# A ring slot of the attention's gathers freed at another step, and the steps of the packed tables in the next block of the setup

## The chip, the cores and the metric

The kernel runs on one core of a Trainium2 chip. The metric is device microseconds of one execution, lower is better. The core has five engines that run their own instruction streams and wait for each other by semaphores: PE (TensorE, matmuls), DVE (VectorE), ACT (ScalarE), POOL (GpSimd) and SP (SyncE, here for transfers alone). Blocks of code end in a barrier of all engines.

## The reference, cut to what matters

A graph of 3125 nodes with 64 features and 103125 edges goes through four layers: a first attention over edge lengths, three rounds of means over neighbours, an attention with eight heads, and a sum over edges. After each layer the input is added and the rows are normalised. The change lies in the attention with eight heads (and in the setup ahead of everything); what it computes is

```python
i, j = (edge_index[0], edge_index[1])
Q = (x @ WQ + bQ).reshape(num_nodes, HEADS, d_k)
K = (x @ WK + bK).reshape(num_nodes, HEADS, d_k)
V = (x @ WV + bV).reshape(num_nodes, HEADS, d_k)
query = Q[j]
key = K[i]
value = V[i]
...
scores = jnp.sum(query * key, axis=-1) / math.sqrt(d_k) + bias
alpha = graph_softmax(scores, j, num_nodes)
weighted = (alpha[..., None] * value).reshape(-1, DIM)
attn_out = jax.ops.segment_sum(weighted, j, num_segments=num_nodes)
```

Edges are sorted by their destination `j`; the sources `i` are random, so the rows of K and V have to be gathered.

## The kernel before, in words

The nodes are 25 windows of 128, the edges 806 tiles of 128. Three tiles are a group. For each window the attention visits the groups that hold edges into it, four to a pass; there are 77 passes, 308 visits and 269 groups, since most windows share a group with the window before: the group at the border is kept and visited again at the start of the next window, and passes are filled up with further visits of the kept group that match nothing. So 1, 2 or 4 visits at the start of a window need no gather, and the windows are some 12 visits long.

The function is `attend`. One visit goes through the engines like this:

- POOL gathers (line 2183, three indirect transfers of 128 rows, 64 of K and 64 of V each) into `rows`, a ring of four slots in the arena. Before a gather it tells DVE that the group two before it has landed (`tell_landed`, `s_landed`), and then waits until the slot is free (line 2207). That a slot is free it sees from `s_half`, the count of visits whose sums PE has done, against the number of the visit that used the slot last (with `again`, the visits without a gather so far, and `passed * more` at a border).
- DVE, in `scores`, waits for `s_landed`, copies the next indices (2270), multiplies keys by queries (2272), adds the bias (2275) and reduces to scores (2278); in `match` it makes the one-hot matrix of the group two visits on (2260, three instructions); in `weigh` it multiplies the values by the weights (2287) and counts that on `s_m`. After `weigh` nothing reads the slot of `rows`.
- ACT takes the exponential of the scores (2343), and copies PE's turned one-hots (2332).
- PE turns the one-hots (2365), fetches the queries by them (2374) and adds the weighted values and the edges' attributes to `acc` (2395, counted on `s_half`). It reads `values` and `into`, not `rows`.
- SP loads the bias (2236) and the attributes (2241).

At the start of a window DVE, ACT, PE and SP read its borders from the packed tables `runs`, a small integer tensor that the setup makes.

`s_half` and `s_m` both start at 4, so that the waits of the first four visits are met:

```python
dve.sem_inc(s_m, 4)
...
pe.sem_inc(s_half, 4)
```

The setup is in two blocks, "strips" and the one behind it. In the first, lines 615 to 758, DVE works out in a chain of small steps where windows begin and end; the last ones (720 to 758) make `runs`, which the attention alone reads. Then come a barrier and a second block, in which SP loads weights and the node features (798 to 804) while DVE waits for them (`dve.wait_ge(s_ld, 96)`, line 810) ahead of its first products (812).

Of the kernel before, what the change touches and what calls it, by code (L numbers as in the profile page):

```python
# [8 lines left out]
I32 = mybir.dt.int32  # L9
# [205 lines left out]
def build(nc, a, out):  # L215
    with Phase(nc, "all") as whole:
# [298 lines left out]
        with Phase(nc, "first") as first:  # L515
# [15 lines left out]
            with Borrowed(nc, "setup", flat) as ph:  # L531
                x_in = ph.sb("x_in", [P, NW, F])
                lens = ph.sb("lens", [P, TT])
                with Borrowed(nc, "strips", flat, ph.at) as pt:
# [17 lines left out]
                    win = pt.sb("win", [P, 8, NW])  # L552
# [5 lines left out]
                    win_i = pt.sb("win_i", [P, 3, NW], I32)  # L558
                    ends_g = pt.sb("ends_g", [P, 2, NW])
                    ends_i = pt.sb("ends_i", [P, 2, NW], I32)  # L560
                    before_g = pt.sb("before_g", [P, NW])
                    again_g = pt.sb("again_g", [P, 2, NW])
                    fresh = pt.sb("fresh", [P, 4, NW])
                    run_f = pt.sb("run_f", [P, 6, NW + 2])
                    run_i = pt.sb("run_i", [P, 6, NW + 2], I32)
# [9 lines left out]
                    with nc.Block() as block:  # L575
# [38 lines left out]
                        def _(dve):  # L614
# [105 lines left out]
                            step(dve.tensor_copy(ends_g[:, 0, :], win[:, 0, :]))  # L720
                            step(dve.scalar_tensor_tensor(ends_g[:, 1, :], win[:, 1, :], -1.0, win[:, 0, :], ALU.add, ALU.add))
                            step(dve.tensor_scalar(ends_g[:, :, :], ends_g[:, :, :], float(THIRD), None, ALU.mult))
                            step(dve.tensor_copy(ends_i[:, :, :], ends_g[:, :, :]))
                            step(dve.tensor_scalar(ends_i[:, :, :], ends_i[:, :, :], THIRD_BIT, None, ALU.logical_shift_right))
                            step(dve.tensor_copy(ends_g[:, :, :], ends_i[:, :, :]))
                            g_lo, g_hi = ends_g[:, 0, :], ends_g[:, 1, :]
                            step(dve.tensor_scalar(g_hi, g_hi, float(RUN - 1), None, ALU.max))
                            step(dve.scalar_tensor_tensor(g_lo, g_hi, float(1 - RUN), g_lo, ALU.add, ALU.min))
                            step(dve.memset(before_g[:, 0:1], float(-GROUPS)))
                            step(dve.tensor_copy(before_g[:, 1:NW], ends_g[:, 1, 0:NW - 1]))  # L730
                            step(dve.tensor_tensor(again_g[:, 0, :], g_hi, before_g[:, :], ALU.subtract))
                            step(dve.tensor_tensor(again_g[:, 1, :], g_lo, before_g[:, :], ALU.is_equal))
                            reused = again_g[:, 0, :]
                            step(dve.scalar_tensor_tensor(reused, again_g[:, 0, :], float(RUN), again_g[:, 1, :], ALU.is_ge, ALU.mult))
                            step(dve.tensor_tensor(g_lo, g_lo, reused, ALU.add))
                            first_new, new, passes, others = g_lo, fresh[:, 0, :], fresh[:, 1, :], fresh[:, 2, :]
                            step(dve.scalar_tensor_tensor(new, g_hi, 1.0, first_new, ALU.add, ALU.subtract))
                            step(dve.scalar_tensor_tensor(passes, new, float(RUN - 1), reused, ALU.add, ALU.add))
                            step(dve.tensor_copy(ends_i[:, 0, :], passes))
                            step(dve.tensor_scalar(ends_i[:, 0, :], ends_i[:, 0, :], 2, None, ALU.logical_shift_right))  # L740
                            step(dve.tensor_copy(passes, ends_i[:, 0, :]))
                            step(dve.scalar_tensor_tensor(others, passes, float(RUN), new, ALU.mult, ALU.subtract))
                            step(dve.memset(run_f[:, :, :], 0.0))
                            step(dve.memset(run_f[:, 1, NW:NW + 2], float(FRONT)))
                            step(dve.memset(run_f[:, 2, NW + 1:NW + 2], float((1 << RUN_BIT) - 1)))
                            step(dve.memset(fresh[:, 3, :], 1.0))
                            ones_w = fresh[:, 3, :]
                            step(dve.tensor_tensor_scan(run_f[:, 3, 0:NW], ones_w, passes, 0.0, ALU.mult, ALU.add))
                            step(dve.tensor_copy(run_f[:, 0, 1:NW + 1], run_f[:, 3, 0:NW]))
                            step(dve.tensor_scalar(run_f[:, 1, 0:NW], g_hi, float(G), float(FRONT + G), ALU.mult, ALU.add))  # L750
                            step(dve.scalar_tensor_tensor(run_f[:, 1, 0:NW], passes, float(-FRONT), run_f[:, 1, 0:NW], ALU.mult, ALU.add))
                            step(dve.tensor_scalar(run_f[:, 4, 0:NW], first_new, float(G), None, ALU.mult))
                            step(dve.tensor_tensor_scan(run_f[:, 2, 1:NW + 1], ones_w, new, 0.0, ALU.mult, ALU.add))
# [1942 lines left out]
```

## Time and profile before

| what | us |
|---|---|
| median of 3 runs | 2940.53 (2938.42 to 2942.13) |
| profiled execution, its own time | 2940.61 |
| profiled execution, span from the first to the last instruction | 2938.9 |
| of it the setup's two blocks, to the first product of the second | 0 to 77.4 |
| of it the attention, from its first gather to its last | 1703 to 2825 |

The times are those of the whole program; the span is what the trace covers. In rows of the timeline the first number is the start in us from the span's start, the second the time from there to the end of the last of the merged instructions, then engine, line, operation, what is written from what, and how many were merged; in brackets stands how long the engine was idle before, and what ended that.

### The profile page before, as it was taken

The page shows a single profiled execution, that of the slowest core. Times are in us where ns is not written, and L with a number is a line of the kernel's source. Part 1 is how long each engine was busy: PE and PEld are TensorE (multiplying, and loading weights), DVE is VectorE, ACT ScalarE, POOL GpSimd, SP SyncE. Part 2 cuts the span into 40 slices and gives each one's busy share as a digit, 9 for nine tenths or more (in the row PEclk, how much of TensorE's full clock was granted, in tenths as well). Part 3 has the DMA queues.
Part 4 walks back from the last instruction along what each step waited for, and adds up shares of the span by engine and source line. Part 5 has one row for each costly group of instructions (what it writes and reads, how often), then busy time and mean ns, then how long its engine had stood idle before and what let it go on. Part 6 is the DMA issues. An engine that isn't in the chain of part 4 may idle for free. (4 is left out here: it accounts for less than half of the span.)

```text
span 2938.9 us, 67436 instructions
## 1 busy us (share of the span) xinstructions
PE 2184.7 (74%) x14142; PEld 1668.4 (57%) x14143; DVE 1898.8 (65%) x7116; ACT 664.5 (23%) x1204; POOL 1729.3 (59%) x1777
## 2 busy tenths in 40 slices
PE   0288989889898888886799757666666666666658
PEld 0155555555555555555699646555555565555547
DVE  7577777777777777756556646555555555555555
ACT  0323332323333232331000112111121121111210
POOL 0277777777777777750001166677766777777622
PEclk6599999999999999995799656555555555555558
DMA  1244554545455454552100123333333333333320
GB/s 33 69 124 130 143 142 129 143 128 143 130 142 141 131 142 128 142 113 60 31 1 2 34 64 77 76 81 80 78 78 77 83 80 78 82 78 78 77 46 12
DMA packets 433015, 264.84 MB, mean 90 GB/s; under 512 B 342821, under 2 KB 384660, under 8 KB 432948
## 3 DMA queue, kind: packets, MB, share of 16 engines
q0 software_dynamic: 68544, 171.40, 22.8%
q1 hardware_dynamic: 294418, 50.75, 9.1%
q10 hardware_dynamic: 69986, 41.88, 4.8%
q8 instruction: 32, 0.52, 0.1%
q14 instruction: 35, 0.29, 0.0%
HBM read 227.37 MB, written 15.97 MB: 83 GB/s over the span
## 5 line engine op out<-in xcount | busy, mean ns | idle before, releaser
L941 POOL DMA_INDIRECT edges_rows<-table,edges_idx x888 | 879.3, 990 | 303.3 <-issue 215.8
L2183 POOL DMA_INDIRECT all_arena<-table_kv,edges_idx x810 | 786.4, 971 | 337.5 <-issue 223.7
L1119 PE MATMUL edges_radial_ps<-edges_rows,edges_into_w 128*128 x1776 | 462.0, 396 | 101.2 <-SPq L958 74.8
L2395 PE MATMUL edges_acc<-edges_values,edges_into 128*128 128x136 f32 x1848 | 484.9, 429 | 7.4 <-DMA edges_values<-in_edge_attr 6.2
L1028 DVE TENSOR_SCALAR edges_cell<-first_ramp,first_strip_key,first_key 128x400 bf16<-128x400 f16 x1184 | 451.7, 381 | 0.0
L1119 PEld LDWEIGHTS edges_radial_ps<-edges_rows,edges_into_w 128*128 128x128 f32 x1776 | 319.3, 190 | 229.2 <-issue 188.9
L2365 PE MATMUL edges_t_ps<-all_ident,edges_into 128*128 128x128 bf16 x930 | 148.4, 293 | 374.3 <-DVE edges_into L2260 373.5
L2395 PEld LDWEIGHTS edges_acc<-edges_values,edges_into 128*128 128x128 f32 x1848 | 403.6, 307 | 26.9 <-DVE edges_values L2287 11.7
L1027 DVE TENSOR_SCALAR edges_low<-first_places,first_src_low 128x128 bf16<-128x128 bf16 x1184 | 337.2, 285 | 0.0
L2270 DVE COPY edges_idx<-all_arena x308 | 58.8, 191 | 414.9 <-POOLq L2188 272.8
L2365 PEld LDWEIGHTS edges_t_ps<-all_ident,edges_into 128*128 128x128 bf16 x930 | 72.9, 122 | 413.5 <-DVE edges_into L2260 400.5
L1033 DVE TENSOR_SCALAR edges_into_w<-first_nodes,first_dst_f,first_weight 128x128 f32<-128x128 f32 x888 | 282.5, 372 | 0.0
L2260 DVE TENSOR_SCALAR edges_into<-edges_nodes,edges_starts,all_arena 128x128 f32<-128x128 f32 x930 | 268.6, 355 | 0.1
L1114 PE MATMUL edges_cells_ps<-edges_cell,edges_low 128*128 128x400 bf16 x1184 | 251.2, 335 | 21.0 <-DVE edges_cell L1028 9.1
L1089 PE MATMUL edges_tan_ps<-all_arena 128*128 128x393 bf16 x1300 | 230.4, 333 | 0.0
L2332 ACT COPY edges_into_t<-edges_t_ps 128x384 bf16<-128x384 bf16 x310 | 148.2, 478 | 349.5 <-PE edges_t_ps L2365 344.0
L1185 ACT ACT_TABLE_LOAD x50 | 64.2, 1283 | 720.5 <-PE edges_radial_ps L1119 720.5
L2374 PEld LDWEIGHTS edges_q_ps<-attention_q,edges_into_t 128*128 128x128 bf16 x2781 | 192.8, 128 | 29.4 <-issue 7.4
L2374 PE MATMUL edges_q_ps<-attention_q,edges_into_t 128*128 (+1 forms) x2781 | 205.1, 235 | 0.0
L2343 ACT ACTIVATE edges_values<-edges_score 128x24 f32<-128x24 f32 x308 | 68.6, 223 | 528.5 <-DVE edges_score L2278 520.6
L1114 PEld LDWEIGHTS edges_cells_ps<-edges_cell,edges_low 128*128 128x128 bf16 x1184 | 101.6, 98 | 150.9 <-DVE edges_cell L1028 92.2
L1089 PEld LDWEIGHTS edges_tan_ps<-all_arena 128*128 128x128 fp8e4 x1300 | 128.9, 102 | 86.6 <-issue 2.5
(392 smaller groups left out, 2489.4 us busy)
## 6 DMA issues: line engine op xcount, KB each, us to landing
edges_values<-in_edge_attr SPq DMA_DIRECT2D x924, 32.0 KB
all_arena<-all_arena ACTq DMA_DIRECT2D x50, 400.0 KB
edges_rows<-table,edges_idx POOLq DMA_INDIRECT x888
all_arena<-in_edge_attr ACTq DMA_DIRECT2D x51, 256.0 KB, 3.8
all_arena<-table_kv,edges_idx POOLq DMA_INDIRECT x810
edges_bias<-bias_kept SPq DMA_DIRECT2D x308, 12.0 KB
bias_kept<-edges_bias_out ACTq DMA_DIRECT2D x52, 64.0 KB
radial<-edges_radial_out ACTq DMA_DIRECT2D x25, 130.0 KB
```

Source lines behind the costliest of these rows:

```text
L941: pool.indirect_dma_start(rows[:, n, :], None, table0, bass.IndirectOffsetOnAxis(ap=idx[:, n:n + 1], axis=0)).then_inc(s_rows[g], 16)
L1027: dve.tensor_scalar(low[:, h, q, :], places[:, :], src_low[:, bass.ds(tile[q], 1)], None, ALU.is_equal)
L1028: last = dve.tensor_scalar(cell[:, h, q, :], ramp[:, :], strip_key[:, q:q + 1], key[:, bass.ds(tile[q], 1)], ALU.add, ALU.is_equal)
L1033: last = dve.tensor_scalar(into_w[:, h, j, :], nodes[:, :], dst_f[:, bass.ds(t, 1)], weight[:, bass.ds(t, 1)], ALU.is_equal, ALU.mult)
L1089: last = nc.tensor.matmul(tan_ps[:, 0:3 * TAN], last_count[:, c, :], parts0[:, side * NW + c, :, :].rearrange("p k f -> p (k f)"), start=( ...
L1114: nc.tensor.matmul(cells_ps[:, q, 0:KEY], low[:, h, q, :], cell[:, h, q, :], start=False, stop=True, skip_group_check=True)
L1119: last = nc.tensor.matmul(radial_ps[:, 0:ROW0], into_w[:, h, j, :], rows[:, bass.ds(slot + h * G + j, 1), :].squeeze(1), start=False, stop ...
L2183: pool.indirect_dma_start(rows[:, n, :], None, table_kv, bass.IndirectOffsetOnAxis(ap=idx[:, n:n + 1], axis=0)).then_inc(s_rows[g], 16)
L2260: last = dve.tensor_scalar(into[:, g, j, :], nodes[:, :], starts[:, bass.ds(w, 1)], dst_f[:, bass.ds(base + (g % 2) * G + j, 1)], ALU.add, ...
L2365: last = nc.tensor.transpose(t_ps[:, g % 2, j * P:(j + 1) * P], halves_of[:, g, j, :, 1], ident16[:, :])
L2374: last = nc.tensor.matmul(q_ps[:, h, j * F:(j + 1) * F], into_t[:, h, j, :], q3[:, bass.ds(w, 1), n, :].squeeze(1), start=(n == 0), stop=( ...
L2395: last = nc.tensor.matmul(acc[:, 0:2 * F + H2], into[:, g, j, :], values[:, h, j, :], start=False, stop=True, skip_group_check=True)
```

## The change

It has two parts. First, POOL's wait for a free slot is on `s_m` instead of `s_half`, with the same number: the slot is free when DVE has weighed the values of its last visit, not when PE has summed them. Second, the 35 steps that make `runs` stand at the head of DVE's work in the second setup block, ahead of its wait for the loads, instead of at the end of the first; the small tensors they use (`win`, `ends_g`, `run_f` and others) are borrowed for both blocks instead of the first.

```diff
@@ attend, gpsimd @@
                                     passed = is_less(pool, there, 4 * i + n - 2)
-                                    pool.wait_ge(s_half, 4 * i + n + 1 + again + passed * more)
+                                    pool.wait_ge(s_m, 4 * i + n + 1 + again + passed * more)
                                     pool.sem_inc(s_seen, 1)
                                     gather(n % RUN)
@@ setup @@
                 lens = ph.sb("lens", [P, TT])
+                win = ph.sb("win", [P, 8, NW])
...
+                run_i = ph.sb("run_i", [P, 6, NW + 2], I32)
                 with Borrowed(nc, "strips", flat, ph.at) as pt:
...
-                    win = pt.sb("win", [P, 8, NW])
...
-                    run_i = pt.sb("run_i", [P, 6, NW + 2], I32)
...
                             step(dve.tensor_copy(visits[0:1, 1, :], win_i[0:1, 1, :]))
 
-                            step(dve.tensor_copy(ends_g[:, 0, :], win[:, 0, :]))
...
-                            step(dve.tensor_tensor(runs[0:1, :, :], run_i[0:1, 0:3, :], run_i[0:1, 3:6, :], ALU.bitwise_or))
...
                     @block.vector
                     def _(dve):
                         step = Chain(dve, s_ch)
+                        step(dve.tensor_copy(ends_g[:, 0, :], win[:, 0, :]))
...
+                        step(dve.tensor_tensor(runs[0:1, :, :], run_i[0:1, 0:3, :], run_i[0:1, 3:6, :], ALU.bitwise_or))
                         dve.wait_ge(s_ld, 96)
```

The order of POOL's instructions in the attention's loop, from the loop's register work to its first group, before. The names in brackets are those under which a semaphore was first made: `edges0_s_attr_ps` is here `s_rows[0]`, and `l0_s_turned_ps` is `s_half`.

```order
L272 ISA
L284 REGISTER_ALU
L2187 ISA
L278 ISA [waits edges0_s_attr_ps]
L2183 DMA all_arena<-table_kv,edges_idx 128x128 [waits l0_s_turned_ps]
L2183 DMA all_arena<-table_kv,edges_idx 128x128 x2
```

and now, where `l0_s_staged` is `s_m`:

```order
L272 ISA
L284 REGISTER_ALU
L2186 ISA
L278 ISA [waits edges0_s_attr_ps]
L2182 DMA all_arena<-table_kv,edges_idx 128x128 [waits l0_s_staged]
L2182 DMA all_arena<-table_kv,edges_idx 128x128 x2
```

Nothing moved on POOL; the wait that stands on the first transfer of a group names another semaphore, and so it is for the other three groups of the loop.

The order on DVE where the first setup block ended and now ends, before (the two branches are the end of a block and the entry of the next):

```order
L717 TENSOR_TENSOR all_visits<-all_arena 1x25
L718 COPY all_visits<-all_arena 1x25
L720 COPY all_arena<-all_arena 128x25
L721 SCALAR_TENSOR_TENSOR all_arena<-all_arena 128x25
L722 TENSOR_SCALAR all_arena<-all_arena 128x50
L723 CAST all_arena<-all_arena 128x50
```

and now:

```order
L717 TENSOR_TENSOR all_visits<-all_arena 1x25
L718 COPY all_visits<-all_arena 1x25
L575 UNCONDITIONAL_BRANCH
L767 UNCONDITIONAL_BRANCH
L770 COPY all_arena<-all_arena 128x25
L771 SCALAR_TENSOR_TENSOR all_arena<-all_arena 128x25
```

The end of the block, and with it the barrier, moved ahead of the steps. The order on DVE at the first products of the second block, before:

```order
L757 TENSOR_SCALAR all_arena<-all_arena 128x81
L758 TENSOR_TENSOR all_runs<-all_arena 1x81
L575 UNCONDITIONAL_BRANCH
L807 UNCONDITIONAL_BRANCH
L812 TENSOR_TENSOR all_arena<-all_arena 64x256
L813 TENSOR_REDUCE all_arena<-all_arena 64x4
```

and now:

```order
L806 CAST all_arena<-all_arena 128x162
L807 TENSOR_SCALAR all_arena<-all_arena 128x81
L808 TENSOR_TENSOR all_runs<-all_arena 1x81
L811 TENSOR_TENSOR all_arena<-all_arena 64x256
L812 TENSOR_REDUCE all_arena<-all_arena 64x4
```

The last steps of `runs` now stand directly ahead of the products that wait for the loads.

## Rows read from the trace of the kernel before

**Rows 1.** The page's first part: busy us, share of the span, instructions, by engine.

```profile
PE 2184.7 (74%) x14142; PEld 1668.4 (57%) x14143; DVE 1898.8 (65%) x7116; ACT 664.5 (23%) x1204; POOL 1729.3 (59%) x1777
```

**Rows 2.** Windows, the attention: us, busy PE, PEld, DVE, ACT, POOL, clock, DMA share, GB/s.

```profile
1703.00:2825.00 1122.00, 739.69 (x5582) 644.23 (x5582) 630.87 (x2461) 223.37 (x662) 785.92 (x810) 0.57 0.37 78
```

**Rows 3.** Line 2183 (POOL's gathers): durations in ns, then its idle time's ends.

```profile
L2183 POOL DMA_INDIRECT all_arena<-table_kv,edges_idx x810: 938/944/1345, 1703.6 to 2824.6; - x162
...
  issue: 223.7, 711
  PE edges_acc L2395: 96.5, 48
```

**Rows 4.** Waits of DVE in the attention: us in total, times, longest.

```profile
DVE edges_idx L2270 <- POOLq L2188: 272.8, 173, 5.2
```

**Rows 5.** Timeline at one change of window: DVE, POOL and PE's sums.

```profile
2026.88 0.35 DVE L2287 TENSOR_TENSOR edges_values<-all_arena,edges_values 128x192 f32<-128x192 f32 x1
...
2032.11 0.18 DVE L2270 COPY edges_idx<-all_arena  x1 [4.88 <-issue]
...
2033.16 0.85 DVE L2260 TENSOR_SCALAR edges_into<-edges_nodes,edges_starts,all_arena 128x128 f32<-128x128 f32 x3
...
2033.34 0.97 POOL L2183 DMA_INDIRECT all_arena<-table_kv,edges_idx  x1 [0.30 <-issue]
...
2033.92 0.35 DVE L2287 TENSOR_TENSOR edges_values<-all_arena,edges_values 128x192 f32<-128x192 f32 x1
...
2034.36 1.70 PE L2395 MATMUL edges_acc<-edges_values,edges_into 128*128 128x136 f32 x6
...
2035.25 0.85 DVE L2260 TENSOR_SCALAR edges_into<-edges_nodes,edges_starts,all_arena 128x128 f32<-128x128 f32 x3
...
2036.02 0.35 DVE L2287 TENSOR_TENSOR edges_values<-all_arena,edges_values 128x192 f32<-128x192 f32 x1
...
2036.86 0.94 POOL L2183 DMA_INDIRECT all_arena<-table_kv,edges_idx  x1 [2.56 <-PE edges_acc L2395]
...
2037.50 0.85 DVE L2260 TENSOR_SCALAR edges_into<-edges_nodes,edges_starts,all_arena 128x128 f32<-128x128 f32 x3
...
2038.11 1.34 POOL L2183 DMA_INDIRECT all_arena<-table_kv,edges_idx  x1 [0.30 <-issue]
...
2038.27 0.35 DVE L2287 TENSOR_TENSOR edges_values<-all_arena,edges_values 128x192 f32<-128x192 f32 x1
```

**Rows 6.** Timeline at other changes of window, the first and last among them.

```profile
1764.38 0.94 POOL L2183 DMA_INDIRECT all_arena<-table_kv,edges_idx  x1 [4.28 <-PE edges_acc L2395]
...
1992.20 0.94 POOL L2183 DMA_INDIRECT all_arena<-table_kv,edges_idx  x1 [1.77 <-PE edges_acc L2395]
...
2174.28 0.35 DVE L2287 TENSOR_TENSOR edges_values<-all_arena,edges_values 128x192 f32<-128x192 f32 x1
...
2174.68 0.96 PE L2395 MATMUL edges_acc<-edges_values,edges_into 128*128 128x136 f32 x6
...
2176.45 0.94 POOL L2183 DMA_INDIRECT all_arena<-table_kv,edges_idx  x1 [8.79 <-PE edges_acc L2395]
...
2817.97 0.94 POOL L2183 DMA_INDIRECT all_arena<-table_kv,edges_idx  x1 [9.62 <-PE edges_acc L2395]
```

**Rows 7.** Timeline of the setup, from the table steps to the first product.

```profile
60.08 0.18 DVE L720 COPY all_arena<-all_arena 128x25 f32<-128x25 f32 x1
...
67.34 0.23 DVE L758 TENSOR_TENSOR all_runs<-all_arena 1x81 int32<-1x81 int32 x1
68.56 0.79 SPq L798 DMA_DIRECT2D all_arena<-in_L_gnn_w_proj  x1
...
71.77 2.68 SPq L804 DMA_DIRECT2D all_arena<-in_x  x1
77.39 0.42 DVE L812 TENSOR_TENSOR all_arena<-all_arena 64x256 f32<-64x256 f32 x1 [9.82 <-DMA all_arena<-in_x]
```

**Rows 8.** Waits of SP in the setup.

```profile
SPq L575 <- PEq L575: 28.8, 1, 28.8
```

More of the change, by code:

```diff
@@ L735, in _ @@
[L735 to L746, printed above, removed]
@@ new lines, in _ @@
+                        step(dve.tensor_copy(ends_g[:, :, :], ends_i[:, :, :]))
+                        g_lo, g_hi = ends_g[:, 0, :], ends_g[:, 1, :]
+                        step(dve.tensor_scalar(g_hi, g_hi, float(RUN - 1), None, ALU.max))
+                        step(dve.scalar_tensor_tensor(g_lo, g_hi, float(1 - RUN), g_lo, ALU.add, ALU.min))
+                        step(dve.memset(before_g[:, 0:1], float(-GROUPS)))
+                        step(dve.tensor_copy(before_g[:, 1:NW], ends_g[:, 1, 0:NW - 1]))
@@ new lines, in _ @@
+                        step(dve.tensor_tensor(again_g[:, 0, :], g_hi, before_g[:, :], ALU.subtract))
+                        step(dve.tensor_tensor(again_g[:, 1, :], g_lo, before_g[:, :], ALU.is_equal))
+                        reused = again_g[:, 0, :]
+                        step(dve.scalar_tensor_tensor(reused, again_g[:, 0, :], float(RUN), again_g[:, 1, :], ALU.is_ge, ALU.mult))
+                        step(dve.tensor_tensor(g_lo, g_lo, reused, ALU.add))
+                        first_new, new, passes, others = g_lo, fresh[:, 0, :], fresh[:, 1, :], fresh[:, 2, :]
@@ new lines, in _ @@
+                        step(dve.scalar_tensor_tensor(new, g_hi, 1.0, first_new, ALU.add, ALU.subtract))
+                        step(dve.scalar_tensor_tensor(passes, new, float(RUN - 1), reused, ALU.add, ALU.add))
+                        step(dve.tensor_copy(ends_i[:, 0, :], passes))
+                        step(dve.tensor_scalar(ends_i[:, 0, :], ends_i[:, 0, :], 2, None, ALU.logical_shift_right))
+                        step(dve.tensor_copy(passes, ends_i[:, 0, :]))
+                        step(dve.scalar_tensor_tensor(others, passes, float(RUN), new, ALU.mult, ALU.subtract))
@@ new lines, in _ @@
+                        step(dve.memset(run_f[:, :, :], 0.0))
+                        step(dve.memset(run_f[:, 1, NW:NW + 2], float(FRONT)))
+                        step(dve.memset(run_f[:, 2, NW + 1:NW + 2], float((1 << RUN_BIT) - 1)))
+                        step(dve.memset(fresh[:, 3, :], 1.0))
+                        ones_w = fresh[:, 3, :]
+                        step(dve.tensor_tensor_scan(run_f[:, 3, 0:NW], ones_w, passes, 0.0, ALU.mult, ALU.add))
+                        step(dve.tensor_copy(run_f[:, 0, 1:NW + 1], run_f[:, 3, 0:NW]))
@@ new lines, in _ @@
+                        step(dve.tensor_scalar(run_f[:, 1, 0:NW], g_hi, float(G), float(FRONT + G), ALU.mult, ALU.add))
+                        step(dve.scalar_tensor_tensor(run_f[:, 1, 0:NW], passes, float(-FRONT), run_f[:, 1, 0:NW], ALU.mult, ALU.add))
+                        step(dve.tensor_scalar(run_f[:, 4, 0:NW], first_new, float(G), None, ALU.mult))
+                        step(dve.tensor_tensor_scan(run_f[:, 2, 1:NW + 1], ones_w, new, 0.0, ALU.mult, ALU.add))
+                        step(dve.tensor_tensor_scan(run_f[:, 5, 0:NW], ones_w, others, 0.0, ALU.mult, ALU.add))
```

46 lines of the change are left out of this document (14 added, 32 removed).

## The prediction

> **What bounds the kernel now.** I read first the busy shares of the whole span [rows 1], and they name no engine: PE is busy 74%, VectorE (DVE) 65%, GpSimd (POOL) 59%. So I went stage by stage. The change touches two of them, the attention (1703 to 2825 us) and the setup at 60 to 78 us. In the attention stage [rows 2] PE is busy 740 of 1122 us, DVE 631, and POOL 786; the reader is to see that POOL is the fullest there, and that this still leaves a third of the stage open.
>
> The view of the gather's line [rows 3] closes most of that third. POOL issues 810 gathers, three to a group, of 0.944 us (median); 711 times it sat idle before one for "issue", 223.7 us in all, so 0.31 us each, which belongs to the gather itself. A gather thus takes 1.25 us and a group 3.75 us, and 810 of them, with a mean of 0.97 us, take 786 + 810 x 0.30 = 1029 of the 1122 us. What is left are real stalls of POOL, and the same view names them: 48 times and 96.5 us its idle time ended with PE's sums, that is, with the wait for a free ring slot. DVE in turn waits 272.8 us for POOL's word that a group has landed [rows 4]. So POOL sets the pace of the stage, everyone else has room, and each microsecond that POOL stalls is a microsecond of the stage.
>
> Where the stalls stand I read from one change of window in the timeline [rows 5]. DVE weighs the last visit of the old window at 2026.88, then is idle for 4.88 us on nothing the profile shows (there it reads the packed tables for the new window), copies indices at 2032.11 and weighs the first visit of the new window at 2033.92. That visit works on the group kept from the old window, in the slot that POOL wants next. PE sums it from 2034.36 to 2036.06, and POOL's next gather starts at 2036.86 after 2.56 us of idleness. Every window has such a place: 24 of them, the first at 1764.38 and the last at 2817.97 [rows 6]. The usual one is near 2.5 us; where the new window has two or four visits on the kept group it is 4.3 to 4.8 or 8.8 to 9.6.
>
> **The change part by part.**
>
> *The slot wait.* POOL now waits for the count of DVE's weighted values instead of that of PE's sums. Both counts start at four and rise by one in each visit, so it is the same visit, seen earlier. In [rows 5] the weighing ends at 2034.27 and the sums end at 2036.06: 1.79 us. From the end of the sums to the start of the gather passed 0.80 us, and I keep that for the new releaser, since the wait and what follows it on POOL are the same. The gather then starts at 2034.27 + 0.80 = 2035.07. The gather before it ended at 2034.31, so POOL is idle for 0.76 us in place of 2.56, of which 0.30 is the usual gap. The saving is 1.79 us.
>
> I read the other 23 places in the same way, taking for each the smaller of the lag from weighing to sums and the idleness above 0.30 us:
> - 15 of them have the full lag, 1.78 to 1.96 us, together 27.1.
> - At three the stall was only 1.77 or 1.78 us (as at 1992.20 [rows 6]), so it goes down to the usual gap: 1.47 or 1.48 each, 4.4.
> - At five PE ran its sums faster: at 2174.68 they take 0.96 us [rows 6] and not 1.70, and the lag from the weighing's end (2174.63) to theirs (2175.64) is 1.01. These give 1.0 to 1.5 each, 5.8.
> - At one POOL waited for a late landing, and 0.2 is left to gain; two smaller stalls that follow a long one give 0.8.
>
> Sum: 27.1 + 4.4 + 5.8 + 1.0 = 38.3 us. A saving at one window is not taken back at the next: the last visit of a window waits for POOL's word of a landing, so DVE's table reads and the kept group's visit move up with POOL.
>
> *What is late next.* After the release DVE has three landed groups to visit before it needs the one released, and it weighs at 2033.92, 2036.02 and 2038.27 [rows 5], 2.10 to 2.25 us apart against POOL's 3.75 for a group. DVE therefore catches up, and the next slot is free long before POOL comes to it. PE no longer stands between a slot and POOL, and its sums keep their own guards (the values' and one-hots' buffers), which are not changed. No instruction is added; POOL's queue holds behind this wait only the next gathers and the words that groups have landed, and both move forward.
>
> *Gathers that meet DVE.* Some gathers take longer: up to 1.345 us against the median of 0.944 [rows 3]. The one at 2038.11 took 1.34; DVE's match (three comparisons, 2037.50 to 2038.35) ended 0.24 us after it began, and the weighing followed at 2038.27 [rows 5]. In the stage 59 gathers take over 1.1 us, 0.32 us above the median in the mean, and in 58 of them the match ended 0 to 0.3 us after their start. In 18 of the 24 released groups the second gather is such a one, because the release is tied to PE's sums. With the new release the three start at about 2035.07, 2036.32 and 2037.57, where the matches end at 2036.10 and 2038.35, some 1.0, 2.0 and 0.8 us after their starts: none is caught. That would give 18 x 0.32 = 6 us. Later groups of a window may be caught that are not today, so the bounds are 6 us gained and, if as many new ones appear in two groups of each window, 15 us lost (48 x 0.32). I take 3 gained.
>
> The Trainium skill speaks against the change here. "SBUF — State Buffer", section "SBUF: two separate sides", says that VectorE in some of its modes holds a port pair that GpSimd needs to write descriptors, for the whole instruction, and that GpSimd is blocked meanwhile. By that rule a gather under a match would be longer by the match's 0.85 us. The trace agrees only in part: the gather at 2033.34 lay under the match of 2033.16 to 2034.01 and took 0.97 us [rows 5].
>
> *The table steps.* 35 small VectorE instructions, from 60.08 to 67.57 us [rows 7], are the last work of the first setup block: SyncE had waited 28.8 us for that block to end [rows 8]. They go behind the barrier, to the head of VectorE's work in the next block. There VectorE is idle for 9.82 us, from 67.57 to 77.39, until the loads have landed; these are issued by SyncE from 68.56 and do not depend on the moved steps. The first block thus ends 7.5 us earlier and the loads start and land 7.5 us earlier. The steps take 7.5 us of a cover that runs from about 68.6 (both engines pass the barrier together) to 77.39, 8.8 us, so 1.3 us of it stays open, and they cost nothing. Bounds: 7.5 gained, or 6 if the steps run slower by a third beside the loads. The last table they write is read in the attention alone.
>
> **The sum.** The profiled execution took 2940.61 us (span 2938.9), the median of the runs 2940.53, so one stands for the other. 2940.6 - 38.3 - 3 - 7.5 = 2891.8; I forecast **2892 us**.
>
> **The rivals.**
>
> *The slot gain does not come (2933).* If POOL, once released, were held by the next thing, the word that a group has landed, or by DVE, only the setup's 7.5 us would be left: 2940.6 - 7.5 = 2933. For it: POOL awaits landing and slot one behind the other, and the landing ended one of the 24. Against: the group whose landing POOL awaits before this slot was issued two groups earlier, 3.75 us before; and DVE's visits are 2.1 to 2.25 us apart [rows 5].
>
> *The freed gathers run under the match (2912).* The released gather starts 0.2 us before the match of 2035.25 begins and lies under it. If each released gather were held for the whole match, 24 x 0.85 = 20 us would be given back: 2912. For it: the long gathers. Against: the gather at 2033.34 [rows 5]. This is what the Trainium skill's page "SBUF — State Buffer" would make of it.
>
> *Slower: POOL falls into step with the match (2981).* If the end of the match came to lie within 0.3 us after a gather's start in the steady run of a window, each of the 270 groups would have one gather longer by 0.32: 86 us lost against 46 gained, 2981. The point from which it decides is the moment of the match against the gather, 0.8 to 1.0 us clear today by the count above. Against: in the steady run the match follows the landing of a group, so its place against the gathers is set by POOL itself, and the change does not touch it.
>
> **How the numbers follow.** Forecast 0.80, slot gain absent 0.07, gathers under the match 0.06, slower 0.03; 0.04 is for what I do not see. The range: its low end is 2940.6 - 51.8 (38.3, 6 and 7.5) - 9 = 2880, where 9 is for an error of 0.4 us in my reading of each of the 24 places; its high end has the table steps at 6, the slot gain at 38.3 and 10 of the 15 us of new long gathers lost: 2906. The rivals outside it hold 0.16 with the one at 2912, so it should hold the time 8 times in 10. About 0.2%, 6 us, is what a measurement of this kernel can tell from no change: faster is then below 2934.6. Forecast and the first two rivals are faster, with half of what I do not see: 0.95; same 0.02; slower 0.03.
>
> **What would show it.** In the profile after, the idle time before POOL's gathers that ends with a releaser other than issue should fall from 96.5 us to near 60, be put down to DVE's weighing, and the usual change of window should show a gap of about 0.8 us; the stage should last some 1081 us. The long second gather of the released groups should be gone. In the setup the loads should be issued from about 61 us, and VectorE should still wait about 1.3 us for them. I am wrong if POOL's gaps shrink and the stage does not (then DVE or a DMA is the bound), or if POOL's gaps stay, ended by landings.

## The result and the profile after

| | before | after |
|---|---|---|
| median, us | 2941.33 (2938.42 to 2942.34, 4 runs) | 2890.55 (2887.13 to 2891.68, 4 runs) |
| ratio, 95% interval | | 0.9827 (0.981 to 0.9844) |
| profiled execution, its own time | 2940.61 | 2890.82 |
| its span | 2938.9 | 2889.0 |
| attention, start of its first gather to end of its last | 1121.9 | 1079.8 |
| of it POOL idle beyond 0.30 us a gather | 92.8 | 56.6 |
| of it the 810 gathers themselves | 786.4 | 780.6 |

The forecast was 2892 us in a range of 2880 to 2906. All lines of the attention and the setup's second block have numbers one or more lower than before. The page of the kernel after, its first part, answers to [rows 1]:

```profile
PE 2167.5 (75%) x14142; PEld 1645.9 (57%) x14143; DVE 1905.9 (66%) x7116; ACT 665.2 (23%) x1204; POOL 1725.0 (60%) x1777
```

The shares hardly move, as shares of a whole span do. The window of the attention (us, busy PE, PEld, DVE, ACT, POOL, clock, DMA share, GB/s) answers to [rows 2], and the gathers' line with what ended POOL's idle time before them to [rows 3]:

```profile
1695.00:2777.00 1082.00, 723.97 (x5583) 622.07 (x5584) 637.49 (x2462) 224.04 (x663) 780.56 (x810) 0.60 0.37 81
```

```profile
L2182 POOL DMA_INDIRECT all_arena<-table_kv,edges_idx x810: 942/947/1327, 1695.1 to 2773.9; - x162
...
  issue: 226.6, 709
  DVE edges_values L2286: 51.9, 32
  DMA all_arena<-table_kv,edges_idx: 20.7, 68
```

The reader is to see three things. The 96.5 us that ended with PE are gone from the list, DVE's weighing stands in their place with 51.9. The landings' 20.7 us are 68 times 0.30, the gap that every gather has, with another name. And nothing else in the list grew by what was gained, so the stage became shorter by it.

One change of window in the timeline, at the same group as [rows 5]:

```profile
2013.20 0.22 DVE L2269 COPY edges_idx<-all_arena  x1 [4.86 <-issue]
...
2014.25 0.85 DVE L2259 TENSOR_SCALAR edges_into<-edges_nodes,edges_starts,all_arena 128x128 f32<-128x128 f32 x3
2014.47 0.94 POOL L2182 DMA_INDIRECT all_arena<-table_kv,edges_idx  x1 [0.30 <-issue]
2015.02 0.35 DVE L2286 TENSOR_TENSOR edges_values<-all_arena,edges_values 128x192 f32<-128x192 f32 x1
...
2015.45 1.70 PE L2394 MATMUL edges_acc<-edges_values,edges_into 128*128 128x136 f32 x6
...
2016.18 0.94 POOL L2182 DMA_INDIRECT all_arena<-table_kv,edges_idx  x1 [0.76 <-DVE edges_values L2286]
2016.35 0.85 DVE L2259 TENSOR_SCALAR edges_into<-edges_nodes,edges_starts,all_arena 128x128 f32<-128x128 f32 x3
...
2017.42 0.95 POOL L2182 DMA_INDIRECT all_arena<-table_kv,edges_idx  x1 [0.31 <-issue]
...
2018.60 0.85 DVE L2259 TENSOR_SCALAR edges_into<-edges_nodes,edges_starts,all_arena 128x128 f32<-128x128 f32 x3
2018.67 0.95 POOL L2182 DMA_INDIRECT all_arena<-table_kv,edges_idx  x1 [0.30 <-issue]
```

The weighing ends at 2015.37 and the gather starts at 2016.18, 0.81 us later, while PE is still in its sums until 2017.15. The three gathers take 0.94 to 0.95 us; the second, which took 1.34 in [rows 5], is no longer caught.

The setup, from the barrier to the first product, answers to [rows 7]:

```profile
60.53 0.78 SPq L758 DMA_DIRECT2D all_arena<-in_L_gnn_w_proj  x1
60.57 0.18 DVE L770 COPY all_arena<-all_arena 128x25 f32<-128x25 f32 x1 [1.03 <-PEq L72]
...
63.74 2.76 SPq L764 DMA_DIRECT2D all_arena<-in_x  x1
...
67.87 0.23 DVE L808 TENSOR_TENSOR all_runs<-all_arena 1x81 int32<-1x81 int32 x1
69.41 0.42 DVE L811 TENSOR_TENSOR all_arena<-all_arena 64x256 f32<-64x256 f32 x1 [1.31 <-DMA all_arena<-in_x]
```

The loads are issued from 60.53 instead of 68.56, and the moved steps run beside them. DVE still waits 1.31 us for the last load, and its first product starts 7.98 us earlier.

### The profile page after: what moved, and what is told of

Read it like the earlier page. It is cut to its first block and busy times, and to the rows that moved or that the text cites. A ratio compares the mean times of both kernels' runs of the same rounds, so it can differ in the third digit from the quotient of the medians.

```text
span 2889.0 us, 67437 instructions
## 1 busy us (share of the span) xinstructions
PE 2167.5 (75%) x14142; PEld 1645.9 (57%) x14143; DVE 1905.9 (66%) x7116; ACT 665.2 (23%) x1204; POOL 1725.0 (60%) x1777
## 5 line engine op out<-in xcount | busy, mean ns | idle before, releaser
L2182 POOL DMA_INDIRECT all_arena<-table_kv,edges_idx x810 | 780.6, 964 | 301.3 <-issue 226.6
L2394 PE MATMUL edges_acc<-edges_values,edges_into 128*128 128x136 f32 x1848 | 467.6, 417 | 11.7 <-DMA edges_values<-in_edge_attr 10.4
L2394 PEld LDWEIGHTS edges_acc<-edges_values,edges_into 128*128 128x128 f32 x1848 | 387.0, 296 | 38.9 <-DVE edges_values L2286 20.1
L2373 PEld LDWEIGHTS edges_q_ps<-attention_q,edges_into_t 128*128 128x128 bf16 x2781 | 185.6, 125 | 28.6 <-issue 7.2
```

The costliest lines, as they stand in the source:

```text
L2182: pool.indirect_dma_start(rows[:, n, :], None, table_kv, bass.IndirectOffsetOnAxis(ap=idx[:, n:n + 1], axis=0)).then_inc(s_rows[g], 16)
L2373: last = nc.tensor.matmul(q_ps[:, h, j * F:(j + 1) * F], into_t[:, h, j, :], q3[:, bass.ds(w, 1), n, :].squeeze(1), start=(n == 0), stop=( ...
L2394: last = nc.tensor.matmul(acc[:, 0:2 * F + H2], into[:, g, j, :], values[:, h, j, :], start=False, stop=True, skip_group_check=True)
```

## The experiments

The theory after the result is the prediction's: POOL sets the attention's pace, PE's sums stood between a slot and POOL, and the moved steps hide behind the loads. All ratios below are to the kernel before, run on the same chip in the same session.

**The two parts apart (e1 and e2).** e1 is the kernel before with the slot wait alone, e2 the changed kernel without it.

```diff
e1, on the kernel before:
-                                    pool.wait_ge(s_half, 4 * i + n + 1 + again + passed * more)
+                                    pool.wait_ge(s_m, 4 * i + n + 1 + again + passed * more)
e2, on the changed kernel:
-                                    pool.wait_ge(s_m, 4 * i + n + 1 + again + passed * more)
+                                    pool.wait_ge(s_half, 4 * i + n + 1 + again + passed * more)
```

> The kernel before with the slot wait alone on the weighed values; the table steps stay in the first setup block. My theory: the earlier release gives 36 us of POOL's idle time and some 6 us of long gathers, and it does not depend on the setup: 42 us below the kernel before, about 2899 us, ratio 0.986. Rival (the two parts work together, or part of the attention's gain came from the setup's shift): less than 38 us, above 2903.

> The table steps moved alone; the slot wait stays on PE's sums. My theory: the steps lie under the wait for the loads, 7.5 us gained, about 2933.5 us, ratio 0.9975, and the first product of the second block waits 1.3 us for its loads. Rival (the cover is too short, or the loads are slowed by the steps): 0 to 5 us gained.

e1 took 2897.59 us, 0.9848 (0.9831 to 0.9864); e2 2935.97 us, 0.9978 (0.9968 to 0.9987). What ended POOL's idle time before its gathers, beside issue, in e1 and then in e2:

```profile
  DVE edges_values L2287: 59.8, 34
```

```profile
  PE edges_acc L2394: 99.2, 54
```

With the slot wait alone PE vanishes from POOL's list, and without it PE is back with 99 us. In e1's trace the stage is 1082.1 us long, 39.8 less than before: 29.7 of POOL's stalls and 10.1 of the gathers, where 36 and 6 were expected. The sum came, its split did not. In e2's trace the stage is 1125.3. The parts add up: by their ratios 1.52% and 0.22%, against 1.73% together. e2's setup shows the other part:

```profile
61.15 0.79 SPq L758 DMA_DIRECT2D all_arena<-in_L_gnn_w_proj  x1
...
69.86 0.42 DVE L811 TENSOR_TENSOR all_arena<-all_arena 64x256 f32<-64x256 f32 x1 [1.14 <-DMA all_arena<-in_x]
```

The first product starts 7.5 us earlier than in [rows 7], as expected. The time fell by 6.1 us, with an interval of 3.8 to 9.4, and by itself it doesn't rule out the rival's 5; in the profiled execution of e2 the attention, which the part doesn't touch, was 3.3 us longer than before.

**The same semaphore, one visit later (e3).** The changed kernel with the slot freed by DVE's next weighing.

```diff
-                                    pool.wait_ge(s_m, 4 * i + n + 1 + again + passed * more)
+                                    pool.wait_ge(s_m, 4 * i + n + 2 + again + passed * more)
```

> The changed kernel, but a slot is free only when the visit after its last one has been weighed: the same count of the same engine, one step later. My theory (what is paid is the time of the release, whoever gives it): that step comes 2.1 us later at the usual change of window, 2.25 at three, 3.5 to 3.7 at four of the long ones, less at the two places with room; together some 57 us, 2947 us, a little slower than the kernel before, and POOL's idle time that DVE's weighing ends goes from 52 to about 110 us. Rival (it is the change of the releasing engine that pays, since PE is no longer in the loop, or it is the count of long gathers): stays below 2915 us.

It took 2945.81 us, 1.0007 (0.9998 to 1.0017), as expected. The change of window again, its last weighing before the release and the gather:

```profile
2034.65 0.35 DVE L2286 TENSOR_TENSOR edges_values<-all_arena,edges_values 128x192 f32<-128x192 f32 x1
...
2035.80 0.94 POOL L2182 DMA_INDIRECT all_arena<-table_kv,edges_idx  x1 [2.86 <-DVE edges_values L2286]
```

The stall is 2.86 us, 2.10 above the 0.76 of the changed kernel, which is the distance of two visits. So it is the moment of the release that counts and not which semaphore carries it: freed by DVE but a visit late, the slot costs more than it did when PE freed it.

**Gathers that meet DVE (e4).** The changed kernel with a second wait on ACT's copies of the one-hots, which end later than the weighing, so that the freed group starts at another moment of DVE's visit.

```diff
                                     pool.wait_ge(s_m, 4 * i + n + 1 + again + passed * more)
+                                    pool.wait_ge(s_tc, 4 * i + n - 1 + again + passed * more)
```

> The changed kernel, and beside the weighed values POOL waits for ACT's copy of the turned one-hots of the group two visits on, which in the trace ends 0.81 us after the weighing (1.0 at three places, 0.72 at four). This moves the freed gather to where the next match ends 0.2 us after its start. Theory A (long gathers come from that match): 18 us for the later release and some 20 more gathers of about 1.25 us, 6 us, together 24: 2915 us, with the first gather of the released groups long and some 58 of 810 over 1.1 us. Theory B (their number is chance, only the release counts): 2909 us and some 38 over 1.1 us.

It took 2913.43 us, 0.9901 (0.9884 to 0.9917). The same change of window:

```profile
2023.12 0.85 DVE L2260 TENSOR_SCALAR edges_into<-edges_nodes,edges_starts,all_arena 128x128 f32<-128x128 f32 x3
...
2023.75 1.30 POOL L2182 DMA_INDIRECT all_arena<-table_kv,edges_idx  x1 [2.01 <-ACT edges_into_t L2332]
2023.89 0.35 DVE L2287 TENSOR_TENSOR edges_values<-all_arena,edges_values 128x192 f32<-128x192 f32 x1
...
2025.36 0.94 POOL L2182 DMA_INDIRECT all_arena<-table_kv,edges_idx  x1 [0.30 <-ACT edges_into_t L2332]
2025.37 0.98 DVE L2260 TENSOR_SCALAR edges_into<-edges_nodes,edges_starts,all_arena 128x128 f32<-128x128 f32 x3
```

The freed gather starts 0.22 us before the match ends and takes 1.30 us, and so it is at 19 of the 24 changes; in the changed kernel it is at none. So the moment of DVE's visit against a gather decides whether it is long. The traces name the instruction more closely, and it is the weighing rather than the match. In the kernel before, 60 gathers have a weighing that starts between 0.07 us before and 0.16 us after their own start. 58 of these take over 1.1 us, and whenever they began they end 1.16 to 1.19 us after the weighing's start: above, 2023.75 with 2023.89 ends at 2025.05; in [rows 5], 2038.11 with 2038.27 ends at 2039.45. Of the other 750 gathers only the stage's first is that long. Where a comparison of the match alone runs 0.17 us after a gather's start, which is so for 164 of them, none takes over 1.04 us; the second gather above, at 2025.36, is such a one.

But the theory's count fails: 41 gathers of the stage are over 1.1 us, not 58, since there are fewer of them away from the changes, and all 810 together take 780.0 us, as much as in the changed kernel. The 22 us by which the stage is longer (1102.2 against 1079.8) are POOL's stalls (79.5 against 56.6), that is, the later release. The time agrees with the theory, for another reason than it gave.

**Shorter sums, before and after (e5, e6, e9 to e12).** If PE's sums stood between a slot and POOL, shorter sums must help the kernel before, and hardly the changed one. The first cut was of columns:

```diff
-                                            last = nc.tensor.matmul(acc[:, 0:2 * F + H2], into[:, g, j, :], values[:, h, j, :],
+                                            last = nc.tensor.matmul(acc[:, 0:F + H2], into[:, g, j, :], values[:, h, j, 0:F + H2],
```

> The kernel before, with PE's sums cut from 136 to 72 columns: the sums of the edges' attributes are left out, so a visit's sums take about 1.70 x 72/136 = 0.90 us instead of 1.70 at the lower granted clock. Theory A (before, PE's sums stand between a slot and POOL): the lag from weighing to sums falls by 0.75 us at 18 changes of window and by some 0.4 at five, about 16 us, with 2 more where four visits of a kept group follow each other: some 2924 us, 0.994 of the kernel before; POOL's gaps fall from 93 to about 76 us, and they still end with PE. Rival B (PE's sums were not what POOL waited for, the new semaphore helps in another way): no change, 2942 us.

> The changed kernel with the same cut: the sums of the edges' attributes are left out. Theory A (PE no longer stands between a slot and POOL): only the visits that follow each other on a kept group can gain, some 2 us: about 2889 us, within 0.1% of the changed kernel's 2890.6. Rival B (PE's sums still set the pace somewhere in the stage, by the guards of the values' or one-hots' buffers): a good part of the 16 us is gained here too, 2875 to 2880 us.

e5 took 2937.44 us, 0.9987 (0.9978 to 0.9996), not 0.994; e6 2888.59 us, 0.9821 (0.9807 to 0.9834). The sums of a visit in e5, with PE's weight loads, and the stage's window (its clock is the number behind POOL's):

```profile
2031.55 1.36 PEld L2395 LDWEIGHTS edges_acc<-edges_values,edges_into 128*128 128x128 f32 x6
2031.58 1.53 PE L2395 MATMUL edges_acc<-edges_values,edges_into 128*128 128x72 f32 x6
```

```profile
1700.00:2822.00 1122.00, 732.34 (x5586) 656.82 (x5586) 633.27 (x2467) 223.62 (x663) 784.29 (x810) 0.51 0.38 78
```

47% of the columns are gone, but the sums went from 1.70 to 1.53 us: the weight loads stayed, at 1.36 after 1.41, and the granted clock of the stage fell from 0.57 to 0.51. The dose was 0.17 us and not 0.75, so e5 decides nothing. The second cut takes whole matmuls out, with their weight loads:

```diff
-                                        for j in range(G):
+                                        for j in range(1):
                                             last = nc.tensor.matmul(acc[:, 0:2 * F + H2], into[:, g, j, :], values[:, h, j, :],
```

> The kernel before, with PE's sums over one of a group's three tiles instead of three: the sums over two tiles are left out, whole matmuls with their weight loads, so a visit's sums take about 0.57 us instead of 1.70 at the lower granted clock (e5, which cut columns, took them to 1.53 alone, by the trace the weight loads of 1.36 us stayed). Theory A (before, PE's sums stand between a slot and POOL): the lag from weighing to sums falls by 1.13 us at 18 changes of window and by some 0.4 at five, 22 us; some 2919 us, 0.9925 of the kernel before; the usual stall falls from 2.5 to about 1.4 us and still ends with PE. Rival B (the sums' length is not what POOL waited for): 2938 to 2942 us, the usual stall above 2.2 us.

> The changed kernel with the same cut: the sums over two of a group's three tiles are left out. Theory A (PE no longer stands between a slot and POOL): within 3 us of the changed kernel, 2888 to 2891 us; the usual stall stays at 0.43 to 0.80 us and ends with DVE's weighing. Rival B (PE's sums still hold up the stage): a good part of the 22 us is gained here too, below 2880 us.

As whole programs these two tell nothing: 19656.7 and 19515.5 us. The sums carry the softmax's denominators too, some came out zero, and the kernel went into its branch for exact shifts and through the attention a second time. Only the first pass through the attention can be read: its stage is 1098.1 us long in e9 (1121.9 before) and 1076.5 in e10 (1079.8 after). e11 and e12 are the same two kernels with the branch closed:

```diff
-                        step(dve.tensor_scalar(low[0:1, 2:3], low[0:1, 1:2], 0.0, None, ALU.is_gt))
+                        step(dve.tensor_scalar(low[0:1, 2:3], low[0:1, 1:2], 1e9, None, ALU.is_gt))
```

> The kernel before with the cut of e9 (the sums over two of a group's three tiles are left out), and with the number against which the smallest seen sum of the softmax is held raised from 0 to 1e9, so that the branch for exact shifts, which e9 entered for want of those sums, is not taken. Theory A (before, PE's sums stand between a slot and POOL): 22 us less than before, as e9 expected, and as e9's attention stage went (1121.9 to 1098.1 us in one profile): 2916 to 2920 us, 0.9915 to 0.993. Rival B: 2938 to 2942 us.

> The changed kernel with the cut of e10 and the same number raised. Theory A (PE no longer stands between a slot and POOL): within 4 us of the changed kernel's 2890.6, that is 2886 to 2891 us, 0.981 to 0.983 of the kernel before. Rival B (PE's sums still hold up the stage): below 2880 us, 0.979.

e11 took 2912.28 us, 0.9909 (0.9894 to 0.9924); e12 2881.33 us, 0.9806 (0.9793 to 0.982). The change of window in e11, and what ended POOL's idle time in e11 and in e12:

```profile
2025.48 0.35 DVE L2287 TENSOR_TENSOR edges_values<-all_arena,edges_values 128x192 f32<-128x192 f32 x1
2025.92 0.79 PE L2395 MATMUL edges_acc<-edges_values,edges_into 128*128 128x136 f32 x2
...
2027.52 1.23 POOL L2183 DMA_INDIRECT all_arena<-table_kv,edges_idx  x1 [1.64 <-PE edges_acc L2395]
```

```profile
  PE edges_acc L2395: 77.5, 61
```

```profile
  DVE edges_values L2286: 45.8, 26
```

The sums take 0.79 us, and the stall shrinks from 2.56 to 1.64 us, by what the lag shrank. The kernel before gains 0.91% by the shorter sums, some 27 us; the changed one 0.21% (0.9827 to 0.9806), some 6. The second figure compares ratios from two sessions, each good to some 0.15 points, and is not clear of noise. Theory A is borne out by the ratio of the two, and the times came out 4 and 5 us below its figures.

The two traces say where. In e11 the stage is 25.7 us shorter than before: POOL's stalls fell by 22.9, the 22 expected, and the gathers by 2.8. In e12 it is 5.8 us shorter than in the changed kernel: stalls 56.6 to 53.3, gathers 780.6 to 778.0. Of the stalls, 2.8 us went at the four places with four visits of a kept group, so there PE still has a part. At the first of them DVE's wait for the fourth visit's bias went from 1.33 to 0.73 us, and its wait of 0.23 us for a query is gone: SP issues that bias behind PE's sums, and the query stands behind sums in PE's order.

**What is left of the stall (e7 and e8).** Of DVE's 4.9 us at the head of a window (4.86 above) the trace names no releaser; it reads the packed tables there. e7 carries one of the four words over from the window before; e8 lets SP load a bias ahead of its wait for PE's sums (`load_bias` holds the wait on `s_prod` and the transfer, as they were).

```diff
e7, on the changed kernel:
+                            kept_first = dve.alloc_register()
+                            dve.reg_alu(kept_first, dve.to_reg(first_on), 0, ALU.add)
                             with dve.Fori(0, NW) as w:
                                 cum, end = of_window(dve, w)
-                                first, _ = first_columns(dve, w)
+                                first = in_range(dve.snap(kept_first), 0, FRONT + G * (GROUPS - RUN), "kept from the window before")
...
+                                dve.reg_alu(kept_first, dve.to_reg(first_next), 0, ALU.add)
e8, on e7, SP's loop over the visits of a pass:
+                                    load_bias(0)
                                     for g in range(4):
...
-                                        sp.wait_ge(s_prod, 4 * v + g + 1)
...
+                                        if g < 3:
+                                            load_bias(g + 1)
                                         sp.wait_ge(s_half, 4 * v + g + 3)
```

> The changed kernel, with DVE carrying a window's first column in a register from the window before instead of reading it from the packed tables again: three reads of a table at the head of a window instead of four, each some 0.72 us of DVE's 4.9 us there. Theory A (what is left of POOL's stall at a change of window is DVE's way from its last visit to the first weighing of the new window): 0.72 us at each of 8 long stalls and the 0.35 us or so by which the usual stall of 0.43 to 0.78 us exceeds the 0.30 us that belongs to a gather, at 16: 11 to 12 us, 2879 us, 0.979 of the kernel before; the usual stall becomes 0.30. Rival B (the stall left is POOL's own time from release to start, or a landing): within 2 us of 2890.6.

> The kernel of e7_carry, with SP loading the bias of the next visit ahead of its wait for PE's sums of the visit before (it stood behind that wait), so that DVE doesn't wait for a bias in visits that follow each other quickly. Theory A (DVE's waits for the bias, 100 us in all in the changed kernel, lie mostly beside POOL's gathers and cost only where four visits of a kept group follow each other): 1.3 us at four such changes of window, some 5 us less than e7_carry, 2874 us; DVE's waits for the bias nearly gone, its waits for POOL's word up by about as much. Rival B (a late bias delays the stage in all windows): 20 us or more less than e7_carry, below 2860 us. Rival C (the earlier transfers meet the gathers' and slow them): slower than e7_carry.

e7 took 2877.45 us, 0.978 (0.9767 to 0.9793): 13 us less than the changed kernel; in the two profiles the stage is 9.5 us shorter (1079.8 to 1070.3), the stalls 10.0. e8 took 2877.98, 0.9783 (0.977 to 0.9797), no less than e7. The same change of window in e7, and the releasers of e7 and e8:

```profile
2009.49 0.34 DVE L2269 COPY edges_idx<-all_arena  x1 [4.22 <-issue]
...
2011.30 0.35 DVE L2286 TENSOR_TENSOR edges_values<-all_arena,edges_values 128x192 f32<-128x192 f32 x1
2011.39 1.08 POOL L2182 DMA_INDIRECT all_arena<-table_kv,edges_idx  x1 [0.30 <-issue]
```

```profile
  DVE edges_values L2286: 40.9, 16
```

```profile
  DVE edges_values L2292: 34.1, 14
```

In e7 DVE's gap is 4.22 us, 0.64 less, and 15 of the 16 usual changes of window stall POOL no more (one by 0.51 us, its gap of 0.30 included). 17 stalls of over 0.36 us are left, four of them of 7.6 to 8.5 us and the rest of 2.4 or less. In e8 DVE's waits turn as theory A said:

```profile
DVE edges_idx L2269 <- POOLq L2187: 152.7, 102, 4.9
DVE edges_prod L2274 <- DMA edges_bias<-bias_kept: 100.0, 130, 1.7
```

```profile
DVE edges_idx L2275 <- POOLq L2187: 256.0, 161, 4.5
...
DVE edges_prod L2280 <- DMA edges_bias<-bias_kept: 6.4, 18, 0.9
```

(the changed kernel first, then e8: us in total, times, longest). The waits for the bias are gone and return as waits for POOL, and from e7 to e8 POOL's stalls fell by 6.3 us (46.6 to 40.3), the 5 us expected. The time did not follow, because the gathers' own time grew by as much, from 780.9 to 787.9 us: 60 of them are over 1.1 us instead of 38. 59 of the 60, and 37 of e7's 38, have a weighing that starts between 0.07 us before and 0.16 us after their own start; the gathers without one take 0.951 us in the mean in e7 and in e8 alike. So this is the give-back of theory C without its cause: away from a weighing the gathers are no slower beside the earlier bias transfers, and what changed is the moment of DVE's visits against the gathers.

## Why the prediction was right

| term | predicted, us | measured in the two profiles, us |
|---|---|---|
| slot wait, POOL's stalls | 38.3 | 36.2 |
| long gathers | 3 (6 gained to 15 lost) | 5.9 gained |
| table steps | 7.5 | 8.0 |
| sum | 48.8 | 49.8 |

The measured sum is the difference of the two profiled times. The three terms make 50.1, so 0.3 us were lost elsewhere.

- **What bounds the kernel.** POOL sets the pace of the attention: e1, e7 and e11 take 29.7, 10.0 and 22.9 us of stalls from POOL, and the stage is 39.8, 9.5 and 25.7 us shorter. e8 adds that it is POOL's whole time, stalls and gathers, that counts.
- **The slot wait.** The price per place came from one lag and one release time, and both held: in the usual place 0.81 us from weighing to gather where 0.80 was taken, and a stall of 0.76 us as forecast. e11 shows the lag itself to be the cost. The term is 2.1 us short, and the next bullet has 1.7 of it. That it came out so near is in part luck: in e1 the same slot wait took 29.7 us of stalls and not 36.2, with 10.1 us from the gathers and not 5.9. What the runs repeat is the two together, 42.1 and 39.8, against 41.3 predicted. At the four changes with four visits the stalls fell by 0.6 to 1.1 us where the lag promised 1.0 to 1.25; there DVE also waits for a bias, which SP issues behind PE's sums, and which the prediction did not name:

```profile
1797.98 0.20 DVE L2274 TENSOR_TENSOR edges_prod<-edges_bias,attention_lift 128x24 f32<-128x24 f32 x1 [1.33 <-DMA edges_bias<-bias_kept]
...
1799.27 0.36 DVE L2286 TENSOR_TENSOR edges_values<-all_arena,edges_values 128x192 f32<-128x192 f32 x1
...
1800.43 0.95 POOL L2182 DMA_INDIRECT all_arena<-table_kv,edges_idx  x1 [8.32 <-DVE edges_values L2286]
```

  In the whole stage this wait went from 45.8 to 100.0 us. Nearly all of it lies beside POOL's gathers, as e8 shows.
- **What is late next.** The step held, though the profile seems to say otherwise. At five groups right behind a freed one POOL's idle time of 0.42 to 0.47 us became one of 0.77 or 0.78, 1.7 us together. One of them before (the freed group's first gather is that of 1992.20 in [rows 6]), and the same one after:

```profile
1993.45 1.31 POOL L2183 DMA_INDIRECT all_arena<-table_kv,edges_idx  x1 [0.30 <-issue]
...
1996.46 0.94 POOL L2183 DMA_INDIRECT all_arena<-table_kv,edges_idx  x1 [0.44 <-issue]
```

```profile
1973.33 0.95 POOL L2182 DMA_INDIRECT all_arena<-table_kv,edges_idx  x1 [0.46 <-issue]
...
1974.26 0.35 DVE L2286 TENSOR_TENSOR edges_values<-all_arena,edges_values 128x192 f32<-128x192 f32 x1
...
1977.56 0.94 POOL L2182 DMA_INDIRECT all_arena<-table_kv,edges_idx  x1 [0.78 <-DVE edges_values L2286]
```

  The profile names a weighing because one had ended 0.69 us before. But each group's slot needs one weighing more than the last group's, and counted so, the one that frees this slot is that of 1974.26. It ended 2.9 us ahead of the gather, and 1.3 to 2.9 us ahead at the other four. What stayed is the time from the freed group's first gather to the next group's: 4.24 to 4.26 us before, 4.21 to 4.23 now. All five groups are the first of a turn of POOL's loop, where it reads the tables anew; that this work is what takes the time is not shown. Before, the long second gather (1.31 us) lay within that time; now it takes 0.94 and the rest is idleness. So some 1.7 of the 5.9 us that the gathers lost were no gain, and the stalls are short by as much.
  No saving was taken back at a later window, as the prediction said: the stage is 42.1 us shorter.
- **Gathers that meet DVE.** The step was right in its place: at none of the 23 changes where POOL waits for the slot has the freed group a long gather; the prediction counted 18 with a long second one. (At the 24th, where POOL waits for a landing, the second takes 1.25 us before and after.) Its instruction was wrong: the long gathers go with the weighing, which begins just ahead of the match's end (e4). In size the step was too small by half, 59 long gathers became 38; the 3 us were a choice between two bounds. The count follows the moment of DVE's visits, which each edit shifts everywhere: 28 in e1, 41 in e4, 60 in e8. By the rule of the Trainium skill's page "SBUF — State Buffer", section "SBUF: two separate sides", taken over the whole match as the prediction took it, the gather at 2014.47, which began 0.22 us into the match of 2014.25 to 2015.10, would have been held until that ended, 0.63 us. The trace does not agree with that reading: it took 0.94 us. The page's hold is for one instruction, and a match is three.
- **The table steps.** The cover was 8.8 us by the prediction and the wait left over 1.3; the trace shows 1.31. Of the 7.98 us at the first product 0.5 were there ahead of the moved steps. In e2's times the whole part is worth 6 us (3.8 to 9.4 by the interval), in its trace 7.5 at the first product.
- **The rivals.** The slot gain came (e1), the gathers were not held under the match (above), and POOL did not fall into step with it for good: 38 long gathers and not 270 more. The mechanism of the last one is real, though, with the weighing in place of the match: e8 lost 7 us to it.

## What to carry to other kernels

A ring slot should be freed by its last reader, not by the next engine in the chain; what that is worth is the lag between the two at those places where the producer truly waits, counted place by place, and not the lag times all visits. A producer that issues without pause has two costs, its stalls and its own duration, and an edit that shortens the one can lengthen the other by moving a neighbour's work against it, so both are to be summed after each edit. Once the wait is gone, look at what the consumer does before its first step: here one word carried in a register instead of read again took 9.5 us more out of the stage, 13 by the times. And a releaser in a profile is inferred: count which event the wait needs before blaming the last one that ended.

## What was not expected of the hardware

- These matmuls' time followed their weight loads more than their columns: from 136 to 72 columns of float32, six of them went from 1.70 to 1.53 us, with 1.36 us of weight loads (e5).
- With work taken from PE its clock fell. The stage's granted clock was 0.57 [rows 2] and 0.60 with full sums, 0.51 with the cut of columns (e5), and 0.50, the lower of the two levels (1.2 of 2.4 GHz), with a third of the sums (e9):

```profile
1699.00:2818.00 1119.00, 583.64 (x4378) 413.36 (x4378) 636.18 (x2480) 225.14 (x668) 783.18 (x810) 0.50 0.38 81
```

- A gather takes up to 0.4 us more when DVE's weighing starts between 0.07 us before and 0.16 us after the gather's own start: 58 of 60 such gathers take over 1.1 us before, 37 of 40 after, 59 of 65 in e8. They end 1.16 to 1.20 us after the weighing's start, whatever their own. Where a comparison of the match alone runs 0.17 us after their start, they take 0.95 to 0.96 us in the mean and at most 1.04 in these three. The weighing follows the match in every visit and no run parted the two, so this is read from the moments of the records and not from an experiment.
